# Correlation matmuls of a post-norm decoder layer: waiting for VectorE's subtraction in place of GpSimd's finished weights

**Profiler page.** The page is one execution under the profiler, slowest core; times in us unless marked ns, Lnnn a source line. Parts: engine busy times, 40 slices in busy tenths (PEclk is TensorE's granted clock), DMA queues, the critical chain, the costliest instruction groups (busy, mean ns, idle before and its releaser), DMA issues.

```text
span 677.4 us, 10552 instructions
## 1 busy us (share of the span) xinstructions
PE 611.6 (90%) x3088; PEld 476.9 (70%) x3088; DVE 492.6 (73%) x1390; ACT 297.4 (44%) x505; POOL 202.1 (30%) x264
## 2 busy tenths in 40 slices
PE   6969999999999999999999978689989989978695
PEld 5758888888888888888888856366666656655462
DVE  5877677767767867776776786667877877876476
ACT  5742643453363364345336364235435435423126
POOL 0423001010010100101001033556765765655405
PEclk9988999999999999999999998789999999999888
DMA  8600101101000100000000164423343343230006
GB/s 362 206 0 16 32 1 32 31 1 31 31 0 30 31 31 0 31 31 0 31 31 2 32 179 133 141 75 101 97 115 101 90 113 93 74 82 1 1 0 248
DMA packets 23666, 44.70 MB, mean 66 GB/s; under 512 B 5232, under 2 KB 6128, under 8 KB 23632
## 3 DMA queue, kind: packets, MB, share of 16 engines
q1 hardware_dynamic: 23632, 44.30, 21.3%
HBM read 23.31 MB, written 4.19 MB: 41 GB/s over the span
## 4 chain that ended last, share of the span: by engine, by line
PE 67%; POOL 12%; DVE 8%; issue 6%; ACT 5%; DMA 1%; SPq 0%; ACTq 0%; POOLq 0%; DVEq 0%
PE ps L426 17%; PE ps L428 17%; PE ps L427 17%; PE ps L731 5%; PE ps L604 3%; POOL picked L1614 3%; POOL x1sl L1542 2%; POOL csl L1542 2%; POOL wgt L1617 2%; PE ps L771 2%; DVE tstat L1288 1%; PE ps L563 1%; PE ps L714 1%; POOL x_all L1581 1%; ACT x1sh L1403 1%
## 5 line engine op out<-in xcount | busy, mean ns | idle before, releaser
L1360 ACT ACTIVATE side<-mag,search 128x1376 int8<-128x1376 f32 x64 | 92.5, 1445 | 18.4 <-DVE search L899 13.9
L1352 ACT ACTIVATE s<-ps 128x1376 f32<-128x1376 f32 x16 | 21.1, 1320 | 148.8 <-PE ps L428 146.4
L426 PE MATMUL ps<-wdh,sth 128*128 128x512 f32 (+1 forms) x176 | 72.9, 414 | 0.0
L428 PE MATMUL ps<-wdh,stl 128*128 128x512 f32 (+1 forms) x176 | 70.8, 402 | 0.0
L427 PE MATMUL ps<-wdl,sth 128*128 128x512 f32 (+1 forms) x176 | 70.3, 399 | 0.0
L426 PE MATMUL ps<-wuh,xsh 128*128 128x512 f32 (+1 forms) x168 | 64.6, 385 | 0.0
L428 PE MATMUL ps<-wgh,xsl 128*128 128x512 f32 (+1 forms) x168 | 62.1, 370 | 0.0
L427 PE MATMUL ps<-wgl,xsh 128*128 128x512 f32 (+1 forms) x168 | 62.1, 370 | 0.0
L428 PE MATMUL ps<-wuh,xsl 128*128 128x512 f32 (+1 forms) x168 | 62.1, 370 | 0.0
L427 PE MATMUL ps<-wul,xsh 128*128 128x512 f32 (+1 forms) x168 | 62.1, 370 | 0.0
L426 PE MATMUL ps<-wgh,xsh 128*128 128x512 f32 (+1 forms) x168 | 62.1, 369 | 0.0
(11 more groups left out here) (226 smaller groups left out, 1547.5 us busy)
## 6 DMA issues: line engine op xcount, KB each, us to landing
vhat<-vhat SPq DMA_DIRECT2D x32, 256.0 KB, 3.7
x_all<-xT_dram SPq DMA_DIRECT2D x16, 256.0 KB, 2.8
x_all<-x_dram SPq DMA_DIRECT2D x16, 256.0 KB, 2.7
cx<-ctx_in_dram SPq DMA_DIRECT2D x16, 256.0 KB, 2.9
khat<-vhat SPq DMA_DIRECT2D x32, 128.0 KB, 2.0
khat<-vhat SPq DMA_DIRECT2D x64, 64.0 KB, 2.0
out_dram<-tout SPq DMA_DIRECT2D x16, 256.0 KB, 2.1
x_all<-w_gateT_dram SPq DMA_DIRECT2D x4, 688.0 KB, 6.2
```

The costliest lines, as they stand in the source:

```text
L426: nc.tensor.matmul(out_ap, lhsT=a[0], rhs=b[0], start=start, stop=False)
L428: return nc.tensor.matmul(out_ap, lhsT=a[1], rhs=b[0], start=False, stop=stop)
L1352: nc.scalar.activation(s[:, p], ps_gate[:, 0:I], ACT.Silu).then_inc(silu_done, 1)
L1360: nc.scalar.activation(side[:], mag[:, p], ACT.Sign, bias=thr[:], scale=-1.0, accum_out=balance[:]).then_inc(balanced, 1)
```

**Starting point.**

| | before |
|---|---|
| time, median of 3 | 679.98 us (679.74 to 680.05) |
| profiled execution | 679.43 us, span 677.4 us |
| busy, share of the span | PE 90%, PEld 70%, DVE 73%, ACT 44%, POOL 30% |
| mean granted clock of TensorE | 0.969 of full speed |
| chain that ended last | PE 67%, POOL 12%, DVE 8%, issue 6%, ACT 5% |

**Task.**

```python
qf = jnp.fft.fft(q, axis=2)
kf = jnp.fft.fft(k, axis=2)
corr = jnp.fft.ifft(qf * jnp.conj(kf), axis=2).real
topk = int(C * np.log(L))                      # 8 of 64 delays
w, idx = jax.lax.top_k(corr.transpose(0, 1, 3, 2), topk)
w = jax.nn.softmax(w, axis=-1)
out = jnp.zeros_like(v)
for i in range(topk):
    g = jnp.minimum(idx[:, :, None, :, i] + pos, L - 1)
    out = out + w[:, :, None, :, i] * jnp.take_along_axis(v, g, axis=2)
```

**Change tried.** The wait in front of the correlation's matmuls is another. In iteration m it was for `wgt_ready` at m-1, which GpSimd's last operation on the weights of tile m-2 signals; now it is for `delay_step` at the count that VectorE's second subtraction of the peak of tile m-2 signals (`DELAY_STEPS` counts a tile, `TOPN + 2` counts into it). The wait of `turn_weights`, and all others, stay.

```diff
                 def correlation():
 
                     pe.wait_ge(crossed, m)
-                    wait(pe, wgt_ready, m - 1)
+                    if not isinstance(m, int) or m >= 2:
+                        pe.wait_ge(delay_step, (m - 2) * DELAY_STEPS + TOPN + 2)
                     for j in range(KD):
                         for h in range(2):
                             mm = nc.tensor.matmul(ps_corr[:, j * P:(j + 1) * P], lhsT=cross[:, 1 - p, h, j * P:(j + 1) * P],
```

**After the run.** The edit saved 2.2% of the run time.

The changed kernel takes 664.64 us (median of 4, 663.82 to 665.56) against 680.00 us before (median of 4, 679.74 to 680.05): a ratio of 0.9775, 95% interval 0.9758 to 0.9792. The forecast was 663.0 us in 660.0 to 668.5. The profiled execution took 665.56 us (span 663.7 us, mean granted clock 0.965), the slowest of the four.

A forecast was written before the change was run, and what follows sets the result against it. It took TensorE's own order, about 11.5 us an iteration, as the new limit, the normalisation nearest behind. 15 to 17 us from 13 iterations plus about 2 from the long wait, less a little for new waits, gave 663.0 us, range 660.0 to 668.5.

The forecast's parts named there:

- the weights would be ready before they are turned: TensorE's second stage: correlation ends at 532.27 us, weights ready 0.9 us by then, so turning waits for nothing, 1.27 us earlier.
- an iteration would lose 1.15 to 1.3 us: Second stage: removing the correlation's wait for the weights shortens each of 13 iterations by this much, 15 to 17 us together.
- TensorE's own order: Second stage: TensorE's sequence of work without the wait allows about 11.5 us an iteration and becomes the limit.
- the nearest other limit: Normalisation: GpSimd's last small operation ends at 533.32 us regardless; ScalarE's application could start about 533.4, 1.15 us earlier.
- the loop through the weights: Chain from finished weights round to finished weights: loses the correlation's 2.02 us and would allow 10.8 us an iteration.
- the one long wait: One of the correlation's 14 waits for the weights, about 3.8 us: gives about 2 us, the rest moves to turning.
- The thirteen usual waits: Correlation's waits for the weights at 1.32 us each, 17.2 us in all; removing them was counted as 15 to 17 us.
- The way to the other side: GpSimd's queue sets when weights finish, so the wait moves to turning and time stays 680 us; within 0.2% had chance 0.05.

**Why the prediction was right, and where its terms were off.**

**The main cause.** TensorE's correlation stood behind the finished weights although it reads only VectorE's cross product, and each iteration it idled about 1.3 us for them. The change lets it run in that time; an iteration fell in the mean from 12.76 to 11.57 us, which over twelve intervals is 14.3 us in the profiled executions; the medians differ by 15.4. With the wait kept and the two calls behind it exchanged, so that the weights are turned first, the kernel took 679.51 us against 679.64: the gain is the filled wait. The weights' lateness was the loop's lateness before: an added GpSimd operation that put them off by 1.00 us cost the kernel before 18.5 us, and the changed kernel 7.6; a steady iteration grew by 1.01 us before, and by 0.34 us in the mean after.

The Trainium skill's page "Perfetto Trace Analysis" (section "Optimization Strategy") says to look on the engine of interest for the gaps between its slices and for the semaphore that each waits for. This case agrees: the row of 21.0 us in front of the correlation, released by GpSimd's weights, was the wait to move, and 15.4 us came of it.

**That the weights would be ready before they are turned, and all behind them move up: right.** The prediction gave them 0.9 us to spare. In the changed kernel they are finished at 524.23 us and turned from 525.1 in the chain, 0.9 later; the timeline has the first turning start at 524.95, 0.7 later. That is what could be borne: with the weights 1.00 us later TensorE waited 0.28 us for them.

**That an iteration would lose 1.15 to 1.3 us: right, at the low side.** It lost 1.19. The low figure of the forecast came from the normalisation, whose start depends on the delayed sum and not on the correlation.

**That TensorE's own order becomes the limit, at 11.5 us: the length was right, the reason only half.** From 453 to 592 us the chain that ended last runs on TensorE except in three places: twice it goes through the normalisation (465 to 469 and 511 to 515 us), and in the last iteration through VectorE up to the cross product. And with half of the correlation left out, 0.9 us less on TensorE in each iteration, the kernel took 664.62 us, nothing less. From the end of the delayed sum, VectorE's sum and statistics, GpSimd's four small operations and ScalarE's application take as long as the correlation, the turning, the spectra and the last matmuls on TensorE: in the changed kernel the application ends at 527.12 and the transposes of its result start at 527.17. The prediction named this as the nearest other limit; it is one of two that end together. The page "Perfetto Trace Analysis" of the Trainium skill (section "Identifying the Most-Contended Engine") advises to optimise the most-contended engine first, and not to judge TensorE by the busy share of its matmuls but, among others, by that of its weight loads. This case agrees with the second: from 453.3 to 592 us, 138.7 us, the matmuls were busy for 137.5, and taking work from them gave nothing. The weight loads were busy for 96.7 and VectorE for 120.6; whether less work on VectorE would give anything was not tried.

**That the loop through the weights would allow 10.8 us: near.** With the added operation, which makes the weights 1.00 us later, the chain ran through them again at 11.91 us an iteration in the mean, so without it that loop would take about 10.9.

**That the one long wait would give about 2 us: this term was mis-sized, it gave 0.3.** The weights were turned 3.8 us earlier there (440.26 for 444.05). But the delayed sum at the end of that iteration began only 0.3 us earlier (451.31 for 451.62); the correlation behind it came 1.54 us earlier, and 1.24 of that is its own wait for the weights, gone as in the other iterations. What lay between ran at a lower clock: from the transposes of the normalised tile to the delayed sum it was 5.59 us before (446.03 to 451.62) and 8.60 after (442.71 to 451.31). Two windows of that iteration up to the next correlation (us; busy time of PE, PEld, DVE, ACT, POOL; the granted clock; DMA), before, from the turning, and then changed, from the transposes:

```profile
444.20:454.80 10.60, 8.68 (x51) 5.35 (x48) 9.56 (x35) 5.17 (x12) 6.13 (x5) 1.00 0.23 61
```

```profile
442.70:453.25 10.55, 10.54 (x43) 6.80 (x43) 6.32 (x23) 3.86 (x10) 6.13 (x5) 0.68 0.21 52
```

The granted clock is 1.00 before and 0.68 after, so part of the stretch ran at the lower of the two levels, 1.2 GHz. TensorE's rows show it, in the kernel before:

```profile
446.03 0.66 PE L740 MATMUL ps<-ident,x 128*128 128x128 f32 x4 [0.69 <-ACT x L1423]
...
447.85 0.40 PE L766 MATMUL ps<-wfsl,x2th 128*128 128x512 f32 x1
448.09 0.40 PE L766 MATMUL ps<-wfsh,x2th 128*128 128x512 f32 x1
...
451.62 1.94 PE L788 MATMUL ps<-spec,io 128*64 128x512 f32 x8
```

and in the changed one:

```profile
442.71 1.12 PE L741 MATMUL ps<-ident,x 128*128 128x128 f32 x4 [1.09 <-ACT x L1424]
...
445.93 0.63 PE L767 MATMUL ps<-wfsl,x2th 128*128 128x512 f32 x1
446.36 0.63 PE L767 MATMUL ps<-wfsh,x2th 128*128 128x512 f32 x1
...
451.31 1.94 PE L789 MATMUL ps<-spec,io 128*64 128x512 f32 x8
```

The matmuls of the last block (L766, now L767) begin 0.24 us apart before and 0.43 after. The page "TensorE: Matmul & The Clock Gate" of the Trainium skill (section "Wait — 56ns, not 53.3ns?") gives 426.7 ns at the lower clock (cold) and 215.7 ns at the full one (warm) for 512 columns, from start to start; 0.43 agrees with the cold figure, and 0.24 lies 0.02 us above the warm one. Ahead of its fall TensorE had idled 1.70 us for the weights and 1.09 us for the normalised tile. In the kernel before one idle of 3.69 us lay ahead of a correlation that took 3.41 us instead of 2.02, at a granted clock of 0.57, and the clock was full behind it; the delayed sum ahead of that idle had already taken 3.59 us instead of 1.94. Why the lower level came in these places was not tried.

**The miss, 663.0 against 664.6, is about the 1.7 us that the long wait fell short.** The thirteen usual waits gave 15.5 us (1.24 and 14.30), inside the 15 to 17 that the prediction counted for them. The profiled execution, the slowest of the four, lost more behind the last correlation. There the mixing matmuls of the tail took 5.67 us for 3.95 before, at a granted clock of 0.65 instead of 1.00, and the end came 2.1 us later after the last correlation. From the last transposes of the normalised tile to the end it is 46.1 us there, and 44.1 us both in the kernel before and in the run with half a correlation, whose tail is the same code as that of the changed kernel; with the GpSimd operation added it is 45.4 us on the kernel before and on the changed one. So the change alone does not bring it. What does, and how much of it is in the median, one trace of each kernel cannot show.

**The way to the other side**, that GpSimd's queue would not move forward and the whole wait would go over to the turning, did not come: GpSimd's queue starts from ScalarE's copy behind the last block's matmuls, and these moved up with the correlation: its first operation there began 5.02 us after the correlation did before (531.52, 536.54) and 5.06 us after (523.06, 528.12).

**What to carry to other kernels.**

When an engine waits in front of work that doesn't read what it waits for, move the wait to the first consumer, and price it by the row of that wait: here 21.0 us waited and 15.4 won. Before taking work from the engine that the chain shows, look for a second chain that ends at the same place: one row, the consumer that starts 0.05 us after another engine's end, pointed to what the shorter correlation then showed, that it gave nothing. In a loop of engines the room of a term is found by lengthening it: 1.00 us more on the weights cost 1.01 us an iteration before the change and 0.34 after.

**What the runs showed of the hardware that was not expected.**

The added GpSimd subtraction took 1.04 us with the same tile as both inputs, and put the next operation off by 1.00. The subtraction ahead of it with two different inputs of the same size, 128x512, took 1.27. TensorE's mixing matmuls took 3.95 us in one profiled execution and 5.67 in another, at a granted clock of 1.00 and 0.65: a difference of 1.7 us in the same 32 matmuls.
